# Building all expert masks ahead of the staging loop in a decoder kernel with a sorted mixture of experts

## The chip, the cores and the metric

One core of a Trainium2 chip runs the whole program. The metric is the device time of one execution in microseconds, taken as the median of several runs. The core has five instruction streams that meet only at semaphores: TensorE (PE in the rows, with its weight loads as PEld), VectorE (DVE), ScalarE (ACT), GpSimd (POOL) and SyncE (SP, transfers only). A `q` behind an engine's name marks work of that engine's instruction queue itself: table loads into registers, address arithmetic, branches.

## The reference, cut to what matters

The program is one decoder layer: attention with a choice of key chunks, a cross attention, and a feed-forward with 32 experts of which each token takes one. 4 x 256 tokens of 256 features make eight tiles of 128 rows. The change lies in the feed-forward:

```python
logits = einsum('bsd,ed->bse', x, router_w)
probs = softmax(logits); top1_w = max(probs); top1_idx = argmax(probs)
w_scaled = clip(round(weight / 0.5), -1, 1) * scale[:, None]
for e in range(32):                                   # expert_masks[e]: 256 x 256 of 0 and 1
    y = einsum('bsi,oi->bso', x, w_scaled * expert_masks[e])
    out = where(top1_idx == e, y * top1_w, out)
x = x + out
```

Here x inside the loop is the normalised x, and the last line adds to the x before the normalisation.

## The kernel before

The attention part takes the first 310 us and is not touched. What follows sorts the 1024 tokens by their expert and multiplies each sorted tile only with the experts that occur in it.

**Tables.** VectorE counts tokens by expert and finds each token's place in the sorted order. From the counts it makes a table `seg_i` of 39 segments: a segment is one (sorted tile, expert) pair, and there are at most 8 + 32 - 1 of them. The table has three parts of ten rows with four entries each: the column of the result (TensorE), the expert number (TensorE), and the column of the tile (VectorE). `exp_f` holds the expert of each segment as a number. `load_row` (line 230) brings the four entries of a row into registers of one engine.

**Scatter and read-back.** GpSimd writes the token rows to a scratch tensor in sorted order with eight indirect transfers (line 354). When all have landed, SyncE and ScalarE each issue two read-backs (line 238) into `xscore`. Meanwhile TensorE turns the sorted expert numbers into columns in PSUM (line 1116) and ScalarE copies these into `expT` (lines 496 and 497): for each sorted token, along the free dimension, its expert. TensorE clears the result banks with matmuls of zeros (line 1123); they wait for the scatter.

**Ramp.** VectorE normalises the sorted rows in four pairs of tiles (line 837), TensorE transposes a pair (line 1133), ScalarE takes the high part of the transposed values (line 500) and VectorE the low part (line 843). The pairs 2 and 3 are worked in between the first products.

**Segments.** For each segment VectorE makes a mask, 1 where a token's expert is the segment's (line 855), and multiplies the tile's high and low parts with it (line 868, shown as L508 with the tiles `pp<-qs,pp`). TensorE multiplies the product with that expert's weights in four matmuls (line 1145) and adds up in PSUM. `stage` does this for a row of four segments on VectorE, `multiply` on TensorE. Four products can stand ready: `stage` waits with `tl["segment"]` for TensorE to be done with the segment four earlier. Masks lie in four places `stage_m`, one mask ahead of the product. Rows 0 and 1 are written out, rows 2 to 8 are a loop, and row 9 is written out with the finishing of tiles between its products:

```python
stage(0, True, next_pair)
sorted_lo(3)
stage(1, False)
with dve.Fori(2, SEG_ROWS - 1) as r:
    stage(r, False)
stage(SEG_ROWS - 1, False, lambda k: finish(0, 0) if k == 0 else finish(1, 2) if k == 1 else None)
```

**Tail.** `finish` scales a tile of results and adds it to the rows (lines 877 and 881), and GpSimd scatters each finished tile to the output (line 360).

Each engine's order is the order of the code; there is no planner.

Of the kernel before, what the change touches and what calls it, by code (L numbers as in the profile page):

```python
# [5 lines left out]
B, S, H = 4, 256, 256  # L6
# [5 lines left out]
P = 128  # L12
KC = H // P
TT = S // P
NT = B * TT
STEPS = NG * 2
SEGS = NT + E_N - 1
SEG_ROWS = (SEGS + 1) // 4
# [21 lines left out]
def program(nc, x, ctxT, smask, kmask, wq, wk, wv, wo, xw, ffw, ffscale, masks, tables, consts, causal, out, scratch):  # L40
# [11 lines left out]
    fp32, f32r, bf16, fp16 = mybir.dt.float32, mybir.dt.float32r, mybir.dt.bfloat16, mybir.dt.float16  # L52
    u32, i32, u8 = mybir.dt.uint32, mybir.dt.int32, mybir.dt.uint8
    ALU, ACT, AX = mybir.AluOpType, mybir.ActivationFunctionType, mybir.AxisListType

    with ExitStack() as ctx:
        def sb(name, shape, dt=fp32):
            return ctx.enter_context(nc.sbuf_tensor(name, shape, dt))
# [4 lines left out]
        def sem(name):  # L63
            return ctx.enter_context(nc.semaphore(name))
# [7 lines left out]
        for i, name in enumerate(SLICES):  # L72
# [12 lines left out]
        pp = sb("pp", [P, 4, 384])  # L85
# [36 lines left out]
        sortedT = qs[:, :, :, :, :].rearrange("p a b c s -> p (a b c s)").bitcast(fp16).rearrange("p (x k n) -> p x k n", x=2, k=KC)  # L122
        expT = values[:, :, :].rearrange("p t n -> p (t n)").bitcast(fp16)[:, 0:NT * P]
        stage_x = pp[:, :, :].rearrange("p a n -> p (a n)")[:, 0:4 * H].bitcast(fp16).rearrange("p (s x k n) -> p s x k n", s=4, x=2, k=KC)
        stage_m = pp[:, :, :].rearrange("p a n -> p (a n)")[:, 4 * H:4 * H + 2 * P].bitcast(fp16).rearrange("p (s n) -> p s n", s=4)
        weighted = spill[:, :].rearrange("p (i n) -> p i n", i=NT)


# [32 lines left out]
        proj = banks[:, 0:2]  # L161
        sc = banks[:, 2:6]
        ot = banks[:, 6]
        y_flat = banks[:, 7]
# [30 lines left out]
        tl = {n: sem("tl_" + n) for n in ("onehot", "counts", "chain", "places", "scattered", "tokens", "row_experts", "normed", "transposed",  # L195
                                          "sortedT", "expert_columns", "expT", "zeros", "tables", "segment", "masked", "staged", "sortedT_hi", "scaled", "finished", "written")}
# [13 lines left out]
        def need(eng, s, n):  # L210

            if not isinstance(n, int) or n > 0:
                eng.wait_ge(s, n)
# [14 lines left out]
        def load_row(engine, table, r):  # L228

            return nc.values_load_multi_w_load_instructions(  # L230
                seg_i[0:1, table, bass.ds(4 * r, 4)], engines=[engine], min_val=0, max_val=((NT - 1) * H, E_N - 1, (NT - 1) * P)[table],
                skip_runtime_bounds_check_because="a tile is a count of at most NT - 1 edges, and an expert lies below E_N as the last edge does")[1]
# [3 lines left out]
        def read_back(eng, m):  # L236

            eng.dma_start(xscore[:, 2 * m:2 * m + 2, :], scratch[2 * m * P:2 * (m + 1) * P].rearrange("(i p) n -> p i n", p=P)).then_inc(back[m], 16)
# [128 lines left out]
        def _(act):  # L367
# [95 lines left out]
            def post_act(p, l):  # L463
                if l == 3:
                    act.wait_ge(cross_max_ready, p + 1)
                    for t in range(TT):
                        i = nc.scalar.activation(post[:, t, :], post[:, t, :], ACT.Exp, bias=xnm[:, t:t + 1],
                                                 accum_out=xsum[:, t:t + 1])
                    i.then_inc(cross_exp_ready, 1)
                if l == 6:  # L470
                    act.wait_ge(x2T_in_bank, p + 1)
                    copy_ot(post[:, :, :].rearrange("p k s -> p (k s)"), x2T_ready)
                if l == 7:
                    act.wait_ge(expert_ready, p + 1)
                    for t in range(TT):
                        i = nc.scalar.activation(logit[:, t, :], logit[:, t, :], ACT.Exp, bias=lnm[:, t:t + 1],
                                                 accum_out=lsum[:, t:t + 1])
                    i.then_inc(logit_exp_ready, 1)
# [10 lines left out]
            for l in range(STEPS):  # L489
                post_act(B - 1, l)  # L490

            act.wait_ge(tl["scattered"], 16 * NT)
            for m in range(1, NT // 2, 2):
                read_back(act, m)
            act.wait_ge(tl["expert_columns"], 1)
            nc.scalar.activation(expT[:, 0:4 * P], proj[:, 0], ACT.Copy)
            nc.scalar.activation(expT[:, 4 * P:NT * P], y_flat, ACT.Copy).then_inc(tl["expT"], 1)
            for m in range(NT // 2):
                act.wait_ge(tl["transposed"], m + 1)
                nc.scalar.activation(sortedT[:, 0, :, 2 * m * P:2 * (m + 1) * P],  # L500
# [5 lines left out]
        def _(dve):  # L506
            def tt(out_, a, b_, op):
                return nc.vector.tensor_tensor(out_, a, b_, op)  # L508
# [317 lines left out]
            exp_f = small[:, 80:80 + SEGS]  # L826
# [5 lines left out]
            def normalise(i):  # L832

                dve.wait_ge(back[i // 2], 16)
                if i > 3:
                    dve.wait_ge(tl["transposed"], i // 2 - 1)
                nc.vector.tensor_scalar((xnrow, post)[(i // 2) % 2][:, i % 2, :], xscore[:, i, 0:H], xscore[:, i, 259:260], xscore[:, i, 260:261],
                                        ALU.subtract, ALU.mult).then_inc(tl["normed"], 1)

            def sorted_lo(m):  # L840

                dve.wait_ge(tl["sortedT_hi"], m + 1)
                nc.vector.scalar_tensor_tensor(sortedT[:, 1, :, 2 * m * P:2 * (m + 1) * P],
                                               (ot[:, :] if m % 2 == 0 else y_flat).rearrange("p (k s) -> p k s", k=KC), XN_UNIT,
                                               sortedT[:, 0, :, 2 * m * P:2 * (m + 1) * P],
                                               ALU.mult, ALU.subtract).then_inc(tl["sortedT"], 1)

            def stage(r, first, between=None):

                cols = load_row(mybir.EngineType.DVE, 2, r)  # L850
                begin = 1 if first else 0

                def mask(k):
                    j = 4 * r + k - 1
                    nc.vector.tensor_scalar(stage_m[:, k], expT[:, bass.ds(cols[k], P)], exp_f[:, bass.ds(j, 1)], None,
                                            ALU.is_equal).then_inc(tl["masked"], 1)
                if first:
                    dve.wait_ge(tl["expT"], 1)
                mask(begin)
                for k in range(begin, 4):  # L860
                    j = 4 * r + k - 1
                    if k < 3:
                        mask(k + 1)
                    if isinstance(j, int) and j < NT:
                        dve.wait_ge(tl["sortedT"], j // 2 + 1)
                    need(dve, tl["segment"], j - 3)
                    dve.wait_ge(tl["masked"], j + 1)
                    tt(stage_x[:, k].rearrange("p x k n -> p (x k) n"), sortedT[:, :, :, bass.ds(cols[k], P)].rearrange("p x k n -> p (x k) n"),
                       stage_m[:, k].unsqueeze(1).to_broadcast([P, 2 * KC, P]), ALU.mult).then_inc(tl["staged"], 1)
                    if between and k < 3:  # L870
                        between(k)

# [10 lines left out]
            def normalise_pair(m):  # L883
                normalise(2 * m)
                normalise(2 * m + 1)
            normalise_pair(0)
            normalise_pair(1)
            sorted_lo(0)
            dve.wait_ge(tl["tables"], 2)

            def next_pair(k):
                normalise_pair(k + 1)
                sorted_lo(k)
# [3 lines that stand above are left out]
            nc.vector.tensor_copy(tok_u[:, :], xscore[:, :, 258]).then_inc(tl["tokens"], 1)  # L897
            with dve.Fori(2, SEG_ROWS - 1) as r:
                stage(r, False)
# [316 lines left out]
```

## Time and profile before

| | |
|---|---|
| median of 3 runs | 388.57 us (386.82 to 388.65) |
| the profiled execution | 387.19 us |
| its span, first to last instruction | 385.4 us |
| busy: TensorE, VectorE, ScalarE, GpSimd | 297.5, 255.1, 226.0, 187.6 us |
| mean granted clock of TensorE | 0.926 |

The busy times are of the whole program. The part that the change touches is the last 60 us, and there the stretches have different limits, so it is read stretch by stretch. Times in the rows are from the start of the span. In the profile an engine's row counts as busy only with work of the engine itself; what its queue does in between is seen as idle time that "issue" ends.

### The profile page before, as it was taken

The page shows a single profiled execution, that of the slowest core. Times are in us where ns is not written, and L with a number is a line of the kernel's source. Part 1 is how long each engine was busy: PE and PEld are TensorE (multiplying, and loading weights), DVE is VectorE, ACT ScalarE, POOL GpSimd, SP SyncE. Part 2 cuts the span into 40 slices and gives each one's busy share as a digit, 9 for nine tenths or more (in the row PEclk, how much of TensorE's full clock was granted, in tenths as well). Part 3 has the DMA queues.
Part 4 walks back from the last instruction along what each step waited for, and adds up shares of the span by engine and source line. Part 5 has one row for each costly group of instructions (what it writes and reads, how often), then busy time and mean ns, then how long its engine had stood idle before and what let it go on. Part 6 is the DMA issues. An engine that isn't in the chain of part 4 may idle for free.

```text
span 385.4 us, 7044 instructions
## 1 busy us (share of the span) xinstructions
PE 297.5 (77%) x2029; PEld 257.9 (67%) x2031; DVE 255.1 (66%) x901; ACT 226.0 (59%) x617; POOL 187.6 (49%) x192
## 2 busy tenths in 40 slices
PE   1997996799999788999978899997878134267740
PEld 0676895789888777988877798986767123045530
DVE  3677678655567787576769768685775538078890
ACT  3777978387686949768694976869566100120000
POOL 4566657465468646455864655586530013400044
PEclk9999999699999999999999999999989755678995
DMA  8991050606000000000000000000000001310011
GB/s 256 387 291 21 2 109 1 111 1 111 0 2 3 1 0 3 0 0 0 0 0 0 0 2 0 3 1 2 0 0 3 0 0 38 120 70 0 0 41 68
DMA packets 6250, 15.85 MB, mean 41 GB/s; under 512 B 784, under 2 KB 3024, under 8 KB 6224
## 3 DMA queue, kind: packets, MB, share of 16 engines
q0 software_dynamic: 2192, 7.15, 8.2%
q1 hardware_dynamic: 3184, 7.36, 5.4%
q10 hardware_dynamic: 848, 1.03, 0.8%
q8 instruction: 12, 0.20, 0.2%
q14 instruction: 14, 0.11, 0.1%
HBM read 17.60 MB, written 2.13 MB: 51 GB/s over the span
## 4 chain that ended last, share of the span: by engine, by line
DVE 33%; PE 31%; ACT 16%; issue 12%; POOL 4%; DMA 2%; DVEq 1%; ACTq 0%; POOLq 0%
PE banks L963 5%; ACT pp L435 5%; PE banks L1145 4%; PE banks L998 4%; ACT oT_hi L377 3%; PE banks L1009 3%; ACT pp L433 3%; DVE banks L644 3%; DVE post L551 3%; DVE small L640 3%; PE banks L969 2%; PE banks L980 2%; DVE xnrow L551 2%; DVE oT_lo L508 2%; DVE small L543 2%
## 5 line engine op out<-in xcount | busy, mean ns | idle before, releaser
L277 POOL TENSOR_TENSOR qs<-qs,tab_sb 128x512 f32<-128x512 f32 (+1 forms) x48 | 53.7, 1119 | 45.7 <-ACT qs L384 45.7
L998 PE MATMUL banks<-pp,values 128*128 128x256 f32 x128 | 40.9, 401 | 12.3 <-ACT pp L428 11.1
L280 POOL TENSOR_TENSOR qs<-qs 128x512 f32<-128x512 f32 x32 | 41.8, 1305 | 17.5 <-DVE qs L508 13.9
L383 ACT ACTIVATE qs<-banks 64x512 f32<-64x512 f32 (+1 forms) x48 | 25.1, 524 | 31.4 <-PE banks L963 25.3
L980 PE MATMUL banks<-kt,qs 128*128 128x264 f32 x128 | 42.5, 414 | 0.0
L328 POOL TENSOR_TENSOR experts<-experts,tern_h 128x512 f16<-128x512 f16 (+1 forms) x32 | 40.0, 1254 | 1.8 <-DVE tern_h L618 1.8
L1009 PE MATMUL banks<-w_hi,oT_hi 128*128 128x256 f32 x128 | 39.3, 307 | 1.9 <-DVE oT_lo L508 1.9
L433 ACT ACTIVATE pp<-banks,small 128x128 f32<-128x128 f32 x64 | 23.5, 367 | 24.7 <-DVE small L644 24.2
L1009 PE MATMUL banks<-w_lo,oT_hi 128*128 128x256 f32 x128 | 36.4, 284 | 0.0
L1009 PE MATMUL banks<-w_hi,oT_lo 128*128 128x256 f32 x128 | 36.3, 283 | 0.0
L650 DVE RECIPROCAL small<-small 128x4 f32<-128x4 f32 x32 | 5.7, 178 | 41.0 <-ACT pp L435 41.0
L450 ACT ACTIVATE pp<-pp,small 128x256 f32<-128x256 f32 x64 | 32.6, 510 | 0.0
L508 DVE TENSOR_TENSOR oT_lo<-banks,oT_hi 128x512 fp32r<-128x512 f32 x32 | 22.1, 692 | 15.7 <-ACT oT_hi L377 15.7
L989 PE MATMUL banks<-con_all,pp 128*128 128x128 f32 x192 | 28.0, 284 | 5.6 <-ACT pp L450 5.4
L998 PEld LDWEIGHTS banks<-pp,values 128*128 128x128 f32 x128 | 19.5, 192 | 17.0 <-ACT pp L428 14.1
L435 ACT ACTIVATE pp<-banks,small 128x256 f32<-128x256 f32 x64 | 30.5, 476 | 0.0
L644 DVE CUSTOM_DVE_ANT_1 banks<-banks,small 128x256 f32<-128x256 f32 x64 | 26.1, 449 | 5.8 <-DVE small L640 5.8
L1145 PE MATMUL banks<-experts,pp 128*128 x156 | 21.9, 294 | 9.9 <-DVE pp L508 9.5
L269 POOL TENSOR_TENSOR small<-small,con_all 128x2 f32<-128x2 f32 x12 | 2.4, 196 | 52.9 <-DVE small L546 52.9
L963 PE MATMUL banks<-xnT_hi,w_hi 128*128 128x256 f32 x128 | 27.5, 297 | 0.6 <-issue 0.6
L360 POOL DMA_INDIRECT out_dram<-xscore,tok_u x8 | 8.7, 1081 | 39.3 <-DVE xscore L508 38.4
L989 PEld LDWEIGHTS banks<-con_all,pp 128*128 128x128 f32 x192 | 22.6, 147 | 7.3 <-ACT pp L450 7.3
(172 smaller groups left out, 909.2 us busy)
## 6 DMA issues: line engine op xcount, KB each, us to landing
experts<-in_masks_dram POOLq DMA_DIRECT2D x8, 512.0 KB, 6.2
experts<-in_wq_dram SPq DMA_DIRECT2D x4, 512.0 KB, 12.8
experts<-in_wo_dram SPq DMA_DIRECT2D x2, 512.0 KB, 12.4
spill<-in_wo_dram SPq DMA_DIRECT2D x2, 512.0 KB, 11.9
rows<-in_x_dram SPq DMA_DIRECT2D x1, 768.0 KB, 13.4
xscore<-scratch_rows SPq DMA_DIRECT2D x2, 264.0 KB, 3.6
xscore<-scratch_rows ACTq DMA_DIRECT2D x2, 264.0 KB, 4.0
experts<-in_wk_dram SPq DMA_DIRECT2D x1, 512.0 KB, 4.5
```

The lines of the kernel that those rows point to most:

```text
L277: nc.gpsimd.tensor_tensor(sw, sw, (sin_sb if width == 1 else sinq_sb)[:, :].unsqueeze(1).to_broadcast([P, width, S]), ALU.mult).then_inc(s ...
L280: nc.gpsimd.tensor_tensor(dst, dst, sw, ALU.add).then_inc(rotation_done, 1)
L328: nc.gpsimd.tensor_tensor(e_ap, e_ap, tern_h[:, :], ALU.mult).then_inc(experts_ready, 1)
L433: nc.scalar.activation(probs[:, h, 0:P], sc[:, 2 * q + h, 0:P], ACT.Exp, bias=nm[q][:, h:h + 1], scale=-1.0, accum_out=sums[q][:, h:h + 1])
L435: last_i = nc.scalar.activation(probs[:, h, P:384], sc[:, 2 * q + h, P:384], ACT.Exp, bias=nm[q][:, 2 + h:3 + h], scale=-1.0, accum_out=su ...
L644: i = nc.vector.tensor_tensor_reduce(out=view, in0=view, in1=selb[:, h].unsqueeze(2).to_broadcast([P, NCH, CHUNK]), scale=1.0, scalar=3.0e ...
L963: i = mm(proj[:, bk, h * S:(h + 1) * S], w(f"Q{g}", a)[:, kc * 512 + hh * D:kc * 512 + (hh + 1) * D], (xnT_hi if c == 0 else xnT_lo)[:, kc ...
L980: mm(bk[:, P:P + S + NCH], qt[:, q, h, P:S], kt[:, g % 2, :], start=True, stop=False)
L989: i = nc.tensor.transpose(sc[:, 2 * q + h, n * P:(n + 1) * P], probs[:, h, n * P:(n + 1) * P], id_sb[:, :])
L998: mm(ot[:, h * S:(h + 1) * S], values[:, 0, g * D:(g + 1) * D], pT[:, h, 0:S], start=True, stop=False)
L1009: i = mm(y[:, t, :], (oT_hi, oT_lo)[a][:, h, t * P:(t + 1) * P], w(f"O{l // 2}", c)[:, hh * H:(hh + 1) * H], start=(l == 0 and h == 0 and ...
L1145: i = mm(sums_flat[:, bass.ds(cols[k], H)], stage_x[:, k, part, kc, :], experts[:, bass.ds(exs[k], 1), kc, :].rearrange("p a n -> p (a n)" ...
```

## The change

All masks are built in a loop of their own, `masks_of_row`, which VectorE runs after the tables and before it normalises the first rows. `stage_m` becomes a buffer of 39 masks instead of four, and a mask is written and read at a computed index. `stage` keeps only the masked product; its wait for its own mask becomes one wait for all 39 ahead of row 0. On ScalarE the copies into `expT` stand before the wait for the scatter instead of behind it.

```diff
-        stage_m = pp[...][:, 4 * H:4 * H + 2 * P].bitcast(fp16).rearrange("p (s n) -> p s n", s=4)
+        stage_m = sb("stage_m", [P, SEGS, P], fp16)
...
+            act.wait_ge(tl["expert_columns"], 1)
+            nc.scalar.activation(expT[:, 0:4 * P], proj[:, 0], ACT.Copy)
+            nc.scalar.activation(expT[:, 4 * P:NT * P], y_flat, ACT.Copy).then_inc(tl["expT"], 1)
             act.wait_ge(tl["scattered"], 16 * NT)
             for m in range(1, NT // 2, 2):
                 read_back(act, m)
-            act.wait_ge(tl["expert_columns"], 1)
-            nc.scalar.activation(expT[:, 0:4 * P], proj[:, 0], ACT.Copy)
-            nc.scalar.activation(expT[:, 4 * P:NT * P], y_flat, ACT.Copy).then_inc(tl["expT"], 1)
...
+            def masks_of_row(r, first):
+                cols = load_row(mybir.EngineType.DVE, 2, r)
+                for k in range(1 if first else 0, 4):
+                    j = 4 * r + k - 1
+                    nc.vector.tensor_scalar(stage_m[:, bass.ds(j, 1), :].rearrange("p a n -> p (a n)"), expT[:, bass.ds(cols[k], P)], exp_f[:, bass.ds(j, 1)], None,
+                                            ALU.is_equal).then_inc(tl["masked"], 1)
...
             def stage(r, first, between=None):
                 cols = load_row(mybir.EngineType.DVE, 2, r)
-                begin = 1 if first else 0
-                def mask(k):
-                    j = 4 * r + k - 1
-                    nc.vector.tensor_scalar(stage_m[:, k], expT[:, bass.ds(cols[k], P)], exp_f[:, bass.ds(j, 1)], None,
-                                            ALU.is_equal).then_inc(tl["masked"], 1)
-                if first:
-                    dve.wait_ge(tl["expT"], 1)
-                mask(begin)
-                for k in range(begin, 4):
+                for k in range(1 if first else 0, 4):
                     j = 4 * r + k - 1
-                    if k < 3:
-                        mask(k + 1)
                     if isinstance(j, int) and j < NT:
                         dve.wait_ge(tl["sortedT"], j // 2 + 1)
                     need(dve, tl["segment"], j - 3)
-                    dve.wait_ge(tl["masked"], j + 1)
                     tt(stage_x[:, k]..., sortedT[...],
-                       stage_m[:, k].unsqueeze(1).to_broadcast([P, 2 * KC, P]), ALU.mult).then_inc(tl["staged"], 1)
+                       stage_m[:, bass.ds(j, 1), :]....to_broadcast([P, 2 * KC, P]), ALU.mult).then_inc(tl["staged"], 1)
...
+            dve.wait_ge(tl["tables"], 2)
+            dve.wait_ge(tl["expT"], 1)
+            masks_of_row(0, True)
+            with dve.Fori(1, SEG_ROWS) as r:
+                masks_of_row(r, False)
             normalise_pair(0)
             normalise_pair(1)
             sorted_lo(0)
-            dve.wait_ge(tl["tables"], 2)
+            dve.wait_ge(tl["masked"], SEGS)
```

What this does to the order is seen in three places. On ScalarE, behind the last exponential of the router (L476); L493 and L494 are the copies into `expT` (named `values`, whose space it uses), L238 the read-backs:

```order
 L476 ACTIVATE small<-small 128x32 [waits expert_ready]
 L476 ACTIVATE small<-small 128x32
+L493 ACTIVATE values<-banks 128x512 [waits tl_expert_columns]
+L494 ACTIVATE values<-banks 128x512
 L238 DMA xscore<-scratch_rows 128x2x264 [waits tl_scattered]
 L238 DMA xscore<-scratch_rows 128x2x264
-L496 ACTIVATE values<-banks 128x512 [waits tl_expert_columns]
-L497 ACTIVATE values<-banks 128x512
 L500 ACTIVATE qs<-banks 128x2x256 [waits tl_transposed] x4
```

The copies no longer stand behind the read-backs and their wait.

On VectorE, the loop over rows 1 to 9 of the new mask loop, which stands between the tables and the first normalise (L837). ISA is an address instruction of the queue, TENSOR_LOAD the load of a table row:

```order
+L885 ISA
+L230 TENSOR_LOAD seg_i
+L853 ISA x2
+L853 TENSOR_SCALAR stage_m<-values,small 128x128
+L853 ISA
+L853 TENSOR_SCALAR stage_m<-values,small 128x128
+L853 ISA x2
+L853 TENSOR_SCALAR stage_m<-values,small 128x128
+L853 ISA x2
+L853 TENSOR_SCALAR stage_m<-values,small 128x128
+L885 REGISTER_ALU
+L885 COMPARE_AND_BRANCH
```

Four masks have seven address instructions between them; in the old staging loop a mask had one each.

On VectorE, the first staged product, behind the low part of the first pair (L843):

```order
 L843 SCALAR_TENSOR_TENSOR qs<-banks,qs 128x2x256 [waits tl_sortedT_hi]
-L230 TENSOR_LOAD seg_i [waits tl_tables]
-L855 ISA [waits tl_expT]
-L855 TENSOR_SCALAR pp<-values,small 128x128
-L855 ISA
-L855 TENSOR_SCALAR pp<-values,small 128x128
-L508 REGISTER_ALU [waits tl_masked,tl_sortedT]
-L508 TENSOR_TENSOR pp<-qs,pp 128x512
+L230 TENSOR_LOAD seg_i [waits tl_masked]
+L508 ISA [waits tl_sortedT]
+L508 TENSOR_TENSOR pp<-qs,stage_m 128x512
```

Two masks are gone from between the low part and the product.

## Rows read from the trace of the kernel before

**Rows 1.** Three stretches: busy time (and instructions) by engine, granted clock, DMA.

```profile
core 0: us, PE busy (x) PEld busy (x) DVE busy (x) ACT busy (x) POOL busy (x), PEclk, DMA share, GB/s
326.50:337.70 11.20, 3.70 (x13) 1.83 (x12) 0.00 (x0) 1.09 (x2) 5.09 (x6) 0.65 0.39 128
338.30:341.60 3.30, 1.30 (x8) 0.84 (x8) 2.44 (x8) 1.19 (x2) 0.00 (x0) 1.00 0.20 69
341.60:347.60 6.00, 4.23 (x20) 2.94 (x20) 4.93 (x15) 1.19 (x2) 0.00 (x0) 0.72 0.01 4
```

**Rows 2.** Timeline, 320 to 338 us: start, duration, engine, instruction, idle before and releaser.

```profile
323.83 3.78 PE L1116 MATMUL banks<-con_all,small 128*128 128x128 f32 x16 [3.30 <-DVE small L815]
...
329.63 0.96 POOL L354 DMA_INDIRECT scratch_rows<-rows,slot_u  x1 [0.30 <-issue]
...
332.16 0.96 POOL L354 DMA_INDIRECT scratch_rows<-rows,slot_u  x1 [0.30 <-issue]
...
335.10 3.19 PE L1123 MATMUL banks<-bias_x,id_bf 128*128 128x512 bf16 x7 [7.50 <-DMA scratch_rows<-rows,slot_u]
...
335.63 0.60 ACT L496 ACTIVATE values<-banks 128x512 f16<-128x512 f32 x1 [16.35 <-issue]
...
336.13 0.59 ACT L497 ACTIVATE values<-banks 128x512 f16<-128x512 f32 x1
...
337.73 0.73 DVE L837 TENSOR_SCALAR xnrow<-xscore 128x256 f32<-128x256 f32 x2 [11.27 <-DMA xscore<-scratch_rows]
```

**Rows 3.** Timeline of the ramp, 338 to 348 us.

```profile
338.52 0.66 PE L1133 MATMUL banks<-con_all,xnrow 128*128 128x128 f32 x4 [0.23 <-DVE xnrow L837]
...
340.62 0.42 DVE L855 TENSOR_SCALAR pp<-values,small 128x128 f16 x2
...
341.69 1.02 PE L1145 MATMUL banks<-experts,pp 128*128 x4 [1.87 <-DVE pp L508]
...
342.50 1.06 PE L1133 MATMUL banks<-con_all,xnrow 128*128 128x128 f32 x4
...
346.57 0.41 DVE L855 TENSOR_SCALAR pp<-values,small 128x128 f16 x2
...
347.61 2.88 PE L1145 MATMUL banks<-experts,pp 128*128 x16 [1.56 <-DVE pp L508]
```

**Rows 4.** Timeline of the segment loop, TensorE: rows 3, 4 and 9 begin.

```profile
353.46 1.96 PE L1145 MATMUL banks<-experts,pp 128*128 x16 [0.27 <-issue]
...
356.27 1.93 PE L1145 MATMUL banks<-experts,pp 128*128 x16 [0.85 <-DVE pp L508]
...
370.29 1.08 PE L1145 MATMUL banks<-experts,pp 128*128 x8 [0.87 <-DVE pp L508]
```

**Rows 5.** Timeline of the segment loop, VectorE: one pass and the next one's start.

```profile
353.18 0.75 DVE L508 TENSOR_TENSOR pp<-qs,pp 128x512 f16<-128x512 f16 x2
...
354.33 0.42 DVE L855 TENSOR_SCALAR pp<-values,small 128x128 f16 x2 [0.40 <-issue]
354.78 0.42 DVE L508 TENSOR_TENSOR pp<-qs,pp 128x512 f16<-128x512 f16 x1
...
356.90 0.42 DVE L855 TENSOR_SCALAR pp<-values,small 128x128 f16 x2 [0.37 <-issue]
```

**Rows 6.** Timeline of the tail, GpSimd: the first two output scatters.

```profile
370.31 0.96 POOL L360 DMA_INDIRECT out_dram<-xscore,tok_u  x1 [37.20 <-DVE xscore L508]
371.58 1.55 POOL L360 DMA_INDIRECT out_dram<-xscore,tok_u  x1 [0.30 <-DVE xscore L508]
```

**Rows 7.** VectorE's queue: ns min/median/max, first and last start; one loop turn, L855 whole.

```profile
L898 DVEq ALU_OP  x1: 40/40/40, 353.4 to 353.4; - x1
L898 DVEq FUSED_REGOPS  x1: 85/85/85, 353.7 to 353.7; - x1
L230 DVEq TENSOR_LOAD <-seg_i x1: 346/346/346, 353.8 to 353.8; - x1
L855 DVEq FUSED_REGOPS  x39: 46/80/93, 340.5 to 370.8; - x39
L855 DVE TENSOR_SCALAR pp<-values,small x39: 245/249/255, 340.6 to 371.4; 128x128 f16 x39
```

More of the change, by code:

```diff
@@ L124, in program @@
         stage_x = pp[:, :, :].rearrange("p a n -> p (a n)")[:, 0:4 * H].bitcast(fp16).rearrange("p (s x k n) -> p s x k n", s=4, x=2, k=KC)
-        stage_m = pp[:, :, :].rearrange("p a n -> p (a n)")[:, 4 * H:4 * H + 2 * P].bitcast(fp16).rearrange("p (s n) -> p s n", s=4)
+        stage_m = sb("stage_m", [P, SEGS, P], fp16)
         weighted = spill[:, :].rearrange("p (i n) -> p i n", i=NT)
@@ L866, in stage @@
                     need(dve, tl["segment"], j - 3)
-                    dve.wait_ge(tl["masked"], j + 1)
                     tt(stage_x[:, k].rearrange("p x k n -> p (x k) n"), sortedT[:, :, :, bass.ds(cols[k], P)].rearrange("p x k n -> p (x k) n"),
-                       stage_m[:, k].unsqueeze(1).to_broadcast([P, 2 * KC, P]), ALU.mult).then_inc(tl["staged"], 1)
+                       stage_m[:, bass.ds(j, 1), :].rearrange("p a n -> p (a n)").unsqueeze(1).to_broadcast([P, 2 * KC, P]), ALU.mult).then_inc(tl["staged"], 1)
                     if between and k < 3:
```

## The prediction

> **What bounds the kernel now.** I read the stages by engine first, then the timeline of the end of the program, then the records of VectorE's instruction queue. The change touches only the last 60 us, so I looked for what each stretch of that end waits for.
>
> From 326.5 to 337.7 us VectorE has nothing to do [rows 1]. It waits 11.27 us for the scattered rows to come back, which it normalises from 337.73 [rows 2]. What ends last there is the chain of eight scatters on GpSimd, one every 1.27 us, the last at 332.16, and behind it the read-back. The expert columns that the masks compare lie in PSUM at 323.83 + 3.78 = 327.61; ScalarE copies them only at 335.63 because its queue holds the wait for the scatter in front of them [rows 2].
>
> Then comes a ramp: normalise, transposes, ScalarE's copy, the low part, two masks at 340.62, the first staged product, the first expert matmul at 341.69 [rows 3]. VectorE and TensorE take turns there until row 1 of the segment table begins on TensorE at 347.61. In the ramp a mask that stands in front of a product counts in full.
>
> From row 3 on it is TensorE that sets the pace: its rows start at 353.46 and six rows later at 370.29, 2.805 us each, though only 1.96 of them is matmul [rows 4]. VectorE's pass takes 354.33 to 356.90, 2.57 us [rows 5]; its first product of that pass ends at 355.20 and TensorE takes it at 356.27 [rows 4, 5]. The row names VectorE's product as what ended TensorE's 0.85 of idle time, but that product had been done for 1.07 us: the gap is TensorE's own turnaround. So VectorE is ahead, and masks removed from this loop free nothing on the path. The tail is eight output scatters on GpSimd that follow each other from 370.31 [rows 6].
>
> **The change, part by part.**
> *ScalarE.* The two copies into expT move in front of the wait for the scatter. They take 336.13 + 0.59 - 335.63 = 1.09 us [rows 2], so expT is ready at about 327.61 + 1.09 + 0.05 = 328.75. ScalarE is idle there and is free again long before it issues its two read-backs at the scatter's end, so these don't move. Cost nothing, gain nothing by itself.
>
> *Masks.* All 39 go into a loop of ten passes (the first with three) on VectorE, ahead of the first normalise. VectorE's queue is in order, so nothing of the ramp can start until the last mask has been handed out. The window that hides them is 328.75 to 337.73, 9.0 us. The 39 masks by themselves would fit: two of them start 0.17 apart (0.42 for both, 0.25 for one) [rows 5, 7], 39 x 0.17 = 6.6 us.
>
> But a pass also has queue work, and in a loop of masks little stands beside it. In the old loop the queue adds to the loop counter at 353.4, takes up the new pass at 353.7, loads the table row at 353.8 in 346 ns, computes the address, and the first mask starts at 354.33 [rows 5, 7]. That is 0.93 us from counter to first mask; only 0.40 of it shows as idle time, since the last two products of the pass before, from 353.18, still ran beside it. In the new loop the masks are handed out before and nothing covers it. Then the addresses: a mask's destination is now stage_m at a computed index, and the order of the program shows two address instructions in front of three of the four masks, one in front of the other. Such an instruction takes 46 to 93 ns, median 80 [rows 7], and I give the additional one 0.10 with its gap. So a pass is 0.93 + 0.10 to the first mask, then 0.17 for the mask with one address instruction and 0.27 for each of the two with two: **1.74 us**.
>
> Pass 0 needs no turnaround: 0.63 from loop start to mask (353.7 to 354.33) and two masks more, 0.97 together, so it ends at 329.7. Nine passes are 15.7, less 0.2 for the first entry without a branch back, plus 0.2 to leave the loop: the first normalise starts at about **345.4** instead of 337.73, **7.7 us later**. Bounds of a pass: 1.55 with the shortest address instructions, 1.90 with the longest; that gives a delay of 6.0 to 9.1. The far lower bound has only the visible idle time beside the masks' spacing, 0.40 + 4 x 0.17 = 1.08, and a delay of 1.8.
>
> By the Trainium skill (Perfetto Trace Analysis, section Per-engine timelines) an instruction of the queue alone is reported by its execution, with fetch, decoding and the push of its semaphore left out. If that weren't so, the durations alone would make a pass near the far lower bound; the starts at 353.4 and 354.33 agree with the rule.
>
> *What comes back in the ramp.* The two masks in front of the first product, 0.42, and the two in front of row 1's first product, 0.42 [rows 3], are gone; their load and addresses run beside the low part in front. That is 0.8 to 0.9 by the first row of the loop if TensorE is as fast as now. It may not be: the four transposes at 338.52 took 0.66 after TensorE had just run its clearing matmuls, the four at 342.50 took 1.06 [rows 3]; the granted clock was 1.00 (2.4 GHz) in the stretch of the first and 0.72 on average, part of it at 1.2 GHz, in that of the second [rows 1]. In the changed kernel the clearing matmuls stay at 335.10 [rows 2], because they wait for the scatter, and TensorE then idles some 8 us before the first transposes. I take these at the slow rate, 0.4 back of the 0.9: gain 0.4 to 0.9, taken 0.45. Rows 1 and 2 take 5.85 together (347.61 to 353.46) and come down to twice TensorE's 2.805 at best: 0 to 0.24, taken 0.1. In the last row two masks of 0.17 lie between the finishing steps: 0 to 0.3, since GpSimd's output chain sets the end, taken 0.15. Gain 0.7 in sum, bounds 0.4 to 1.4.
>
> *The scatter beside the masks.* Three scatters (329.63 to 332.16) are now issued while VectorE works. One output scatter took 1.55 instead of 0.96 where VectorE was busy beside it [rows 6]. Three times 0.59 would bring the rows 1.8 us later, at 339.5, still before 345.4: nothing, while the mask loop is the later of the two.
>
> **Sum.** 7.7 - 0.7 = +7.0 us. The profiled execution took 387.19 us, so 394.2. That execution lies 1.4 under the median 388.57 of the runs (386.82 to 388.65), against which it would be 395.6. I take the middle, **394.9 us**.
>
> **Rivals.**
> *Hidden masks, faster.* If a queue with nothing in front of it turns a pass round in 0.88 us or less, the loop ends before the rows arrive and the gain of the ramp stays: 387.2 - 0.7 = 386.5 to 387.9, with 1.4 of gain 385.8. It decides at a pass of 0.97, where delay and gain cancel. For it: the masks fit at 0.17. Against: the table load alone is 0.35, the counter-to-mask stretch 0.93. 5%.
> *A cheaper pass.* Pass of 1.08 to 1.45, the queue overlapping load and addresses better than the old loop shows: delay 1.8 to 5.1, net +0.3 to +4.4, 388 to 392. 10%.
> *VectorE held up by GpSimd.* A mask that has to stand aside while a scatter is generated: at most three times 0.96 = 2.9 us more, so +9.9 and 397.1 to 398.5. Nothing in rows 2 to 6 shows VectorE stretched beside a scatter. The Trainium skill (SBUF — State Buffer, section SBUF: two separate sides) says that VectorE, in certain fast modes, and GpSimd hold a shared port exclusively, whoever starts first, and that descriptors written by GpSimd then wait; the 1.55 beside 0.96 agrees with one direction of it. 10%.
> *TensorE slow through the ramp.* The idle 8 us leave TensorE at the low level for the first rows of segments too, 1.5 us more: near 396.4. 5%.
>
> **How the numbers follow.** The forecast, masks ending 6.0 to 9.1 us late, has 70% and by itself spans 392 to 397. The range 391.4 to 397.6 holds it, the slow TensorE, the top of the cheaper pass and half of the hold-up, some 8 in 10. A measurement here tells about 0.5%, 1.9 us, from no change. Faster: the hidden masks, 0.05. Within: the low end of the cheaper pass, 0.04. Slower: the rest, 0.91.
>
> **What the profile after would show.** Masks on VectorE from about 329.3 in ten groups 1.7 us apart, with idle gaps between groups that nothing but issue ends; the first normalise at about 345 with its rows landed long before; expT copied at 327.7; the read-backs unmoved; in the ramp no mask; TensorE's rows still 2.8 us apart; VectorE's product loop shorter and waiting for TensorE. I am wrong if groups are under 1 us apart, or if the normalise still waits for the read-back.

## The result and the profile after

The changed kernel takes 395.08 us (median of 4 runs, 394.24 to 395.16) against 388.54 us of the kernel before on the same chip (4 runs): a ratio of 1.0174, 95% interval 1.0142 to 1.0206, so 1.4 to 2.1% slower. The profiled execution took 395.16 us, its span is 393.4 us.

That span is 8.0 us longer than the one of before, but 1.05 us of this arise ahead of the change: the expert columns start at 324.88 instead of 323.83 [rows 2], after an attention part in which the granted clock was low in three more places. The code there is the same, and in the profiled executions of the kernels below these columns start anywhere from 323.81 to 326.04. For a comparison of times, 1.05 is therefore taken off those of after.

The expert columns on TensorE, then ScalarE, VectorE and the read-back, in the timeline (the answer to [rows 2]):

```profile
324.88 3.78 PE L1117 MATMUL banks<-con_all,small 128*128 128x128 f32 x16 [3.30 <-DVE small L815]
...
328.70 0.60 ACT L493 ACTIVATE values<-banks 128x512 f16<-128x512 f32 x1 [8.36 <-PE banks L1117]
329.19 0.59 ACT L494 ACTIVATE values<-banks 128x512 f16<-128x512 f32 x1
...
330.65 0.58 DVE L853 TENSOR_SCALAR stage_m<-values,small 128x128 f16 x3 [3.13 <-ACT values L494]
331.79 1.11 DVE L853 TENSOR_SCALAR stage_m<-values,small  x4 [0.56 <-issue]
...
333.57 0.95 DVE L853 TENSOR_SCALAR stage_m<-values,small  x4 [0.67 <-issue]
...
335.45 0.95 DVE L853 TENSOR_SCALAR stage_m<-values,small  x4 [0.93 <-issue]
335.65 0.89 SPq L238 DMA_DIRECT2D xscore<-scratch_rows  x2
...
337.15 0.95 DVE L853 TENSOR_SCALAR stage_m<-values,small  x4 [0.76 <-issue]
...
345.69 0.94 DVE L853 TENSOR_SCALAR stage_m<-values,small  x4 [0.76 <-issue]
346.58 0.74 DVE L837 TENSOR_SCALAR xnrow<-xscore 128x256 f32<-128x256 f32 x2
```

The masks come in ten groups, and nothing ends the 0.76 us between two groups but issue: VectorE's queue is at work on a table load and addresses, and the engine has no instruction. From 335.45 to 345.69 six passes take 10.24 us, 1.71 each. The normalise has lost its releaser: in [rows 2] the read-back ended its wait, now it follows the last mask directly. It starts 10.93 us after SyncE issued the read-back. In the kernel before, whose normalise starts at 337.73 [rows 2], that is 3.13:

```profile
334.60 0.89 SPq L238 DMA_DIRECT2D xscore<-scratch_rows  x2
```

So VectorE is **7.80 us** late there (10.93 - 3.13). In the experiments below where the normalise waits for the read-back it starts 2.95 to 3.03 after the issue.

Three stretches by engine: the scatter's end, the rest of the masks, the ramp (the answer to [rows 1]):

```profile
327.60:338.80 11.20, 3.71 (x12) 1.78 (x12) 4.47 (x19) 1.08 (x2) 5.04 (x6) 0.50 0.39 129
338.80:346.50 7.70, 0.54 (x2) 0.00 (x0) 4.51 (x20) 0.00 (x0) 0.00 (x0) 0.50 0.16 58
346.50:356.00 9.50, 6.19 (x28) 4.57 (x28) 6.98 (x18) 2.39 (x4) 0.00 (x0) 0.60 0.01 3
```

From 338.8 to 346.5 VectorE works almost alone (TensorE has 0.54 us left of its clearing matmuls), and it is busy in 4.51 of 7.70 us. TensorE's granted clock is 0.50 (1.2 GHz) there and 0.60 on average in the ramp.

TensorE and VectorE in the ramp and the segment loop, and the first output scatters (the answer to [rows 3 to 6]):

```profile
347.37 1.11 PE L1134 MATMUL banks<-con_all,xnrow 128*128 128x128 f32 x4 [8.03 <-DVE xnrow L837]
...
349.99 0.42 DVE L508 TENSOR_TENSOR pp<-qs,stage_m 128x512 f16<-128x512 f16 x1
...
350.59 1.03 PE L1146 MATMUL banks<-experts,pp 128*128 x4 [1.25 <-DVE pp L508]
...
356.05 1.93 PE L1146 MATMUL banks<-experts,pp 128*128 x16 [1.08 <-DVE pp L508]
...
362.53 1.74 DVE L508 TENSOR_TENSOR pp<-qs,stage_m 128x512 f16 x4 [1.07 <-PE banks L1146]
...
378.56 1.06 PE L1146 MATMUL banks<-experts,pp 128*128 x8 [0.85 <-DVE pp L508]
378.62 0.96 POOL L360 DMA_INDIRECT out_dram<-xscore,tok_u  x1 [44.45 <-DVE xscore L508]
...
379.88 1.23 POOL L360 DMA_INDIRECT out_dram<-xscore,tok_u  x1 [0.30 <-DVE xscore L508]
```

From the normalise to row 1 on TensorE it is 9.47 us, before 337.73 to 347.61, 9.88 [rows 2, 3]: 0.41 came back. From row 1 to row 9 it is 22.51 us, before 22.68 [rows 3, 4]: 0.17. From row 9 to the end of the span 14.84, before 385.4 - 370.29 = 15.11: 0.27. Together 0.85. TensorE's rows are still some 2.8 us apart (22.51 / 8); what the loop lost in masks, VectorE now spends waiting for TensorE (1.07 us a pass). So on the path 7.80 - 0.85 = +6.95 us, and the medians differ by 6.54.

VectorE's queue over two passes of the mask loop (the answer to [rows 7]; columns as there):

```profile
L885 DVEq ALU_OP  x3: 40/40/40, 343.0 to 346.4; - x3
L885 DVEq COMPARE_BRANCH  x3: 50/56/56, 343.1 to 346.5; - x3
L885 DVEq FUSED_REGOPS  x2: 85/85/85, 343.2 to 344.9; - x2
L230 DVEq TENSOR_LOAD <-seg_i x2: 343/344/345, 343.4 to 345.1; - x2
L853 DVEq FUSED_REGOPS  x18: 65/93/93, 342.5 to 346.3; - x18
```

By the records' starts, a pass begins 0.40 us after the last mask with the load (in between counter, branch and the row's address), the load takes 0.34, two mask addresses 0.27; then the masks follow 0.17, 0.26 and 0.26 apart: 1.01 + 0.69 = 1.70.

### The profile page after: what moved, and what is told of

Same layout as the page of the kernel before. It is cut to its first block, busy times and chain, and to the rows that moved or that the text cites. A ratio compares the mean times of both kernels' runs of the same rounds, so it can differ in the third digit from the quotient of the medians.

```text
span 393.4 us, 7067 instructions
## 1 busy us (share of the span) xinstructions
PE 301.5 (77%) x2029; PEld 261.8 (67%) x2031; DVE 257.8 (66%) x901; ACT 226.1 (57%) x617; POOL 186.0 (47%) x192
## 3 DMA queue, kind: packets, MB, share of 16 engines
q10 hardware_dynamic: 848, 1.03, 0.8%
## 4 chain that ended last, share of the span: by engine, by line
PE 32%; DVE 32%; ACT 17%; issue 12%; DVEq 3%; POOL 2%; DMA 1%; ACTq 0%; POOLq 0%
PE banks L964 5%; PE banks L999 5%; ACT pp L435 4%; PE banks L1146 4%; ACT oT_hi L377 3%; PE banks L1010 3%; DVE post L551 3%; ACT pp L433 3%; DVE banks L644 3%; DVE small L640 2%; DVE pp L508 2%; PE banks L970 2%; PE banks L981 2%; PE banks L1000 2%; DVE oT_lo L508 2%
## 5 line engine op out<-in xcount | busy, mean ns | idle before, releaser
L277 POOL TENSOR_TENSOR qs<-qs,tab_sb 128x512 f32<-128x512 f32 (+1 forms) x48 | 52.7, 1097 | 46.7 <-ACT qs L384 46.7
L999 PE MATMUL banks<-pp,values 128*128 128x256 f32 x128 | 42.2, 412 | 12.7 <-ACT pp L428 11.5
L981 PE MATMUL banks<-kt,qs 128*128 128x264 f32 x128 | 44.2, 428 | 0.0
L979 PE MATMUL banks<-kt,qs 128*128 128x128 f32 x128 | 28.1, 303 | 0.0
L1146 PE MATMUL banks<-experts,pp 128*128 x156 | 20.3, 281 | 10.0 <-DVE pp L508 10.0
```

The lines of the kernel that those rows point to most:

```text
L277: nc.gpsimd.tensor_tensor(sw, sw, (sin_sb if width == 1 else sinq_sb)[:, :].unsqueeze(1).to_broadcast([P, width, S]), ALU.mult).then_inc(s ...
L981: mm(bk[:, P:P + S + NCH], qt[:, q, h, P:S], kt[:, g % 2, :], start=True, stop=False)
L999: mm(ot[:, h * S:(h + 1) * S], values[:, 0, g * D:(g + 1) * D], pT[:, h, 0:S], start=True, stop=False)
L1146: i = mm(sums_flat[:, bass.ds(cols[k], H)], stage_x[:, k, part, kc, :], experts[:, bass.ds(exs[k], 1), kc, :].rearrange("p a n -> p (a n)" ...
```

## The experiments

The theory on record: the delay is work of VectorE's queue, which is in order and which a loop over masks leaves uncovered. The rivals: the masks' own work is too long there (39 of them, or masks held up by the scatters beside them); the moved copies or read-backs do it; TensorE's low clock in the ramp does it. The median of the kernel before, in the runs that these share, is 387.9 us.

**The same 39 masks without a loop.**

```diff
-            masks_of_row(0, True)
-            with dve.Fori(1, SEG_ROWS) as r:
-                masks_of_row(r, False)
+            for r in range(SEG_ROWS):
+                masks_of_row(r, r == 0)
```

> The changed kernel with the mask loop written out: the same 39 masks with the same sizes, but no branch, and one address instruction for a mask instead of up to two, as destination and expert number stand at fixed places. Theory A (the queue's work in a pass sets the pace): a row is one table load, 0.35 us, and four times about 0.13 us, so 0.9 instead of 1.71; the first normalise starts some 9.3 us after expT instead of 16.8, within 0.5 us of the rows' landing; the time falls by about 7.4 us against the changed kernel, to 387.2 to 388, and lies 0.5 to 1 us under the kernel before. Theory B (the masks' own work on VectorE, or its port shared with GpSimd's scatter, sets the pace): the masks are the same and lie denser beside the scatter, so little changes: 394 to 395.

Measured: 386.84 us (10 runs, 386.26 to 388.45), ratio 0.9976 (0.9956 to 0.9996). The 8 us are gone, with all masks and all ten table loads still ahead of the normalise. VectorE in the timeline, and the mask addresses in its queue from 334 to 338.8 us:

```profile
330.12 0.59 DVE L853 TENSOR_SCALAR stage_m<-values,small 128x128 f16 x3 [3.13 <-ACT values L494]
331.01 1.59 DVE L853 TENSOR_SCALAR stage_m<-values,small 128x128 f16 x8 [0.30 <-issue]
333.07 1.60 DVE L853 TENSOR_SCALAR stage_m<-values,small 128x128 f16 x8 [0.47 <-issue]
334.83 4.13 DVE L853 TENSOR_SCALAR stage_m<-values,small 128x128 f16 x20 [0.16 <-issue]
338.87 0.73 DVE L837 TENSOR_SCALAR xnrow<-xscore 128x256 f32<-128x256 f32 x2
...
L853 DVEq FUSED_REGOPS  x22: 46/46/46, 334.1 to 338.5; - x22
```

Twenty masks stand without a gap in 4.13 us, 0.83 for a row where the loop takes 1.71. By the records' starts the masks of a row are 0.165 apart, and 0.35 after the last one the next row's first begins: the table load still counts, but next to nothing else does. Without the loop's variable the destinations are constants, so there is one address instruction of 46 ns a mask; the loop has seven of up to 93 ns for four masks. The normalise follows expT by 9.61 us instead of 16.80. It starts 3.54 after the read-back's issue, so even here the masks end some 0.4 us late. About as much was lost beside the scatters: the two rows from 331.01 took 2.06 us instead of 1.7, with a gap of 0.47 ahead of 333.07, in which a scatter starts (332.73).

**The copies alone.** Of the change, only the order on ScalarE:

```diff
-            act.wait_ge(tl["scattered"], 16 * NT)
-            for m in range(1, NT // 2, 2):
-                read_back(act, m)
             act.wait_ge(tl["expert_columns"], 1)
             nc.scalar.activation(expT[:, 0:4 * P], proj[:, 0], ACT.Copy)
             nc.scalar.activation(expT[:, 4 * P:NT * P], y_flat, ACT.Copy).then_inc(tl["expT"], 1)
+            act.wait_ge(tl["scattered"], 16 * NT)
+            for m in range(1, NT // 2, 2):
+                read_back(act, m)
```

> The kernel before with ScalarE's two copies moved in front of the wait for the scatter, and nothing else. Theory A: expT is ready 8 us earlier, nobody uses it earlier, no change: 387.5 to 388.5. If the copies delayed the read-backs on the same queue, the first normalise would start later than 11.4 us after the tables and the time would rise.

Measured: 387.57 us, ratio 0.9998 (0.9978 to 1.0017). The normalise waits for the read-back as before:

```profile
339.79 0.73 DVE L837 TENSOR_SCALAR xnrow<-xscore 128x256 f32<-128x256 f32 x2 [11.14 <-DMA xscore<-scratch_rows]
```

**A loop of three passes, and of six.** In the kernel before, with the copies moved as above, the masks of the first rows are built ahead of the normalise by row 0 and a loop, into a buffer at a computed index as in the change; the rest stays in the staging loop. EARLY is 4 in the one and 7 in the other:

```diff
+        early_m = sb("early_m", [P, 4 * EARLY, P], fp16)
...
+            early_masks(0)
+            with dve.Fori(1, EARLY) as r:
+                early_masks(r)
             normalise_pair(0)
...
-            with dve.Fori(2, SEG_ROWS - 1) as r:
+            for r in range(2, EARLY):
+                stage(r, False)
+            with dve.Fori(EARLY, SEG_ROWS - 1) as r:
                 stage(r, False)
```

> The new mask loop cut to three passes (rows 1 to 3; with row 0 fifteen masks), the masks of rows 4 to 9 left in the staging loop. Theory A: the loop is not harmful in itself, only where it is longer than the wait: it ends 1.3 + 3 x 1.71 + 0.1 = 6.5 us after expT, before the rows land, so the time is that of the version with rows 0 and 1 early, 385.8, or up to 387 where TensorE runs the ramp at the low clock. If a loop with branches and computed addresses in front of the normalise cost by itself, 388 or more.

> The new mask loop cut to six passes (rows 1 to 6), the masks of rows 7 to 9 left in the staging loop. Theory A: it ends 1.3 + 6 x 1.71 + 0.1 = 11.7 us after expT, 2.7 us after the rows land; less the 0.4 to 0.9 us of the ramp the time is 1.8 to 2.3 us above the kernel before, 389.7 to 390.3, on a line with the three passes (no delay) and the nine (7.8 us). If it were the masks' own time or GpSimd's scatter beside them, six passes would be no slower than the kernel before, as 27 masks take 27 x 0.17 = 4.6 us.

Measured: three passes 386.07 us, ratio 0.9948 (0.9929 to 0.9967); six passes 389.56 us, ratio 1.0051 (1.0031 to 1.0071). VectorE and SyncE's issue, with three passes and then with six:

```profile
335.04 0.94 DVE L855 TENSOR_SCALAR early_m<-values,small  x4 [0.94 <-issue]
...
338.17 0.73 DVE L839 TENSOR_SCALAR xnrow<-xscore 128x256 f32<-128x256 f32 x2 [2.19 <-DMA xscore<-scratch_rows]
```

```profile
335.24 0.90 SPq L240 DMA_DIRECT2D xscore<-scratch_rows  x2
...
340.18 0.94 DVE L855 TENSOR_SCALAR early_m<-values,small  x4 [0.76 <-issue]
341.07 0.73 DVE L839 TENSOR_SCALAR xnrow<-xscore 128x256 f32<-128x256 f32 x2
```

With three passes the rows still come last, by 2.19 us, and the loop costs nothing. With six the normalise stands behind the loop, 11.66 us after expT and 5.83 after the issue: 2.7 late. Nine passes were 7.8 late: three more for 5.1 us, 1.70 each. With three passes the same rate would end the masks 2.4 us early, and the wait there is 2.19. So once the window is full, each further pass costs its 1.7 us.

**Two rows and three rows a pass.** The loop of the change with fewer branches:

```diff
-            with dve.Fori(1, SEG_ROWS) as r:
-                masks_of_row(r, False)
+            masks_of_row(1, False)
+            with dve.Fori(1, SEG_ROWS // 2) as h:
+                masks_of_row(h * 2, False)
+                masks_of_row(h * 2 + 1, False)
```

```diff
-            with dve.Fori(1, SEG_ROWS) as r:
-                masks_of_row(r, False)
+            with dve.Fori(0, 3) as h:
+                for i in range(3):
+                    masks_of_row(h * 3 + (1 + i), False)
```

> The changed kernel with rows 0 and 1 of the masks written out and then four loop passes of two rows each: half the branches, the same loads and nearly the same address instructions in the loop. Theory A: a pass of two rows is twice 1.71 less one turnaround (about 0.35 from counter to the address of the next load), 3.07; four of them, plus 1.05 and 0.91 for the written-out rows, make 14.2 us instead of 16.8, so 2.6 us less than the changed kernel, about 392.5. Theory B: no change, 395. A third reading, that the branches alone cost (a fetch that the rows don't show): half of the 7.8 us of delay, about 391.

> The changed kernel with three rows of masks in a loop pass, three passes behind row 0. Two rows a pass had saved only 0.5 us: the gap behind the branch had grown from 0.12 to 0.27 us and a gap of some 0.12 had come up inside the pass. If both gaps come with the length of the loop's body, a pass of three rows costs about 3 x 1.71 = 5.1 again, the loop is no shorter, and the first normalise stands 16.2 to 16.8 us behind expT. If the turnaround alone were the saving, as expected for two rows, a pass is 3 x 1.71 less twice 0.35, 4.4, and the normalise stands some 14.7 us behind expT.

Measured: two rows 395.05 us (ratio 1.0173, 1.0138 to 1.0209), the same as the change; three rows 395.44 us in a single run (the kernel before beside it: 388.42). The expectation of the first is missed by 2.5 us. VectorE with two rows a pass, two passes, and with three rows, the first row of two passes:

```profile
337.92 1.05 DVE L853 TENSOR_SCALAR stage_m<-values,small  x4 [0.99 <-issue]
...
339.49 0.95 DVE L853 TENSOR_SCALAR stage_m<-values,small  x4 [0.51 <-issue]
...
341.35 1.05 DVE L853 TENSOR_SCALAR stage_m<-values,small  x4 [0.92 <-issue]
...
342.91 0.94 DVE L853 TENSOR_SCALAR stage_m<-values,small  x4 [0.51 <-issue]
```

```profile
338.04 0.95 DVE L853 TENSOR_SCALAR stage_m<-values,small  x4 [1.05 <-issue]
...
342.99 0.95 DVE L853 TENSOR_SCALAR stage_m<-values,small  x4 [0.99 <-issue]
```

A pass of two is 341.35 - 337.92 = 3.43 us, twice 1.71. From the last mask of a row to the first of the next (a mask is 0.25 long) it is 0.77 inside the pass, where the change has 1.02, but 1.16 over the branch; and one of the two rows takes 1.05 for its masks instead of 0.95, with a gap in it. So of the 0.25 saved inside, 0.14 go to the branch and 0.10 to the masks. A pass of three is 4.95 us against 5.13 for three of the change. By the records, the second load of a pass needs an address instruction of its own, and the empty time behind a branch is 0.13 us with one row a pass and 0.27 with two and with three. Why it is longer there is not shown.

**TensorE kept busy through the masks.** The change with 24 more clearing matmuls, which add zeros:

```diff
+            for i in range(24):
+                mm(banks[:, 1 + i % 5, :], id_bf[:, :], bias_x[:, :, :].rearrange("p t s -> p (t s)"), start=False, stop=False, skip_group_check=True)
```

> The changed kernel with 24 more clearing matmuls behind the eight (they add zeros to the same result banks), so that TensorE works through most of the 8 us in which it waits for the first normalise. If the ramp gave 0.4 us back because TensorE ran at the low clock, the first eight transposes fall from 1.1 to about 0.66 us for four and the time by 0.4 to 0.9 us, to 394.2 to 394.7. If the clock plays no part in the ramp, no change, 395. Slower by more than 0.3 only if the added matmuls run into the first transposes.

Measured: 395.17 us, ratio 1.0186 (1.0149 to 1.0222), which can't be told from the change. In the trace its effect is there:

```profile
339.01 5.74 PE L1126 MATMUL banks<-bias_x,id_bf 128*128 128x512 bf16 x24
347.26 0.66 PE L1136 MATMUL banks<-con_all,xnrow 128*128 128x128 f32 x4 [2.51 <-DVE xnrow L837]
...
350.84 1.06 PE L1136 MATMUL banks<-con_all,xnrow 128*128 128x128 f32 x4
```

The first transposes take 0.66 instead of 1.11 and the ramp 8.99 us instead of 9.47; the third transposes are at 1.06 again. Written out and with six passes, where the first four transposes take 0.66 too, the ramp is 8.92 and 9.02 us. So TensorE's clock is worth some 0.5 us in these traces, a fraction of what one loop of masks costs; the 394.2 to 394.7 that was expected did not come in the median.

**Only the masks of rows 0 and 1 early, written out.** The kernel before with the copies moved; the masks of the two rows that stand in the ramp are built ahead of the normalise at constant places. EARLY is 2 here; a second kernel runs over the rows 0, 1 and 9 instead.

```diff
+            for r in range(EARLY):
+                early_masks(r)
             normalise_pair(0)
```

> The kernel before with ScalarE's copies moved forward and only the seven masks of rows 0 and 1 built early, written out, into a buffer of their own; the staging loop keeps its masks. Theory A and the reading that only the ramp's masks lie on the path: they take some 2 us of the 9 us window, the normalise starts when the rows land, as before, and the ramp gains the 0.8 to 0.9 us of the two pairs of masks, with TensorE as warm as before: 387.7, and the staging loop's masks stay hidden behind TensorE. If masks in the staging loop did lie on the path, the gain would be clearly under that of the written-out version with all 39. Slower than before: only if moving work in front of the normalise costs by itself, 388.5 to 390.

> The version with rows 0 and 1 early, and the masks of the last row early too, written out: eleven masks, some 3.2 us of the 9 us window. The last row's masks stand between the finishing steps; without them a finished tile comes up to 0.3 us earlier, unless GpSimd's chain of output scatters sets the end: 0 to 0.3 us less than 385.8.

Measured: 385.78 us (12 runs, 385.19 to 387.56), ratio 0.9952 (0.9934 to 0.997), and with row 9 386.17 us, ratio 0.9948 (0.9928 to 0.9968). Both beat the kernel before by 0.5%, where 387.7 was expected of the first; in the medians row 9's masks add nothing that can be measured. VectorE's and TensorE's part of the ramp in the first of them:

```profile
329.57 0.59 DVE L855 TENSOR_SCALAR early_m<-values,small 128x128 f16 x3 [3.13 <-ACT values L496]
330.45 0.74 DVE L855 TENSOR_SCALAR early_m<-values,small 128x128 f16 x4 [0.30 <-issue]
...
337.65 0.73 DVE L839 TENSOR_SCALAR xnrow<-xscore 128x256 f32<-128x256 f32 x2 [6.46 <-DMA xscore<-scratch_rows]
...
341.72 0.66 PE L1146 MATMUL banks<-con_all,xnrow 128*128 128x128 f32 x4
...
345.82 2.00 PE L1158 MATMUL banks<-experts,pp 128*128 x16 [0.85 <-DVE pp L510]
```

The masks are done 6.46 us before the rows come. The ramp takes 8.17 us (337.65 to 345.82) instead of 9.88, so 1.71 came back, twice what the masks in it are worth; the difference stands in TensorE's work from the first expert matmuls on, the third transposes at 0.66 instead of 1.06 above all [rows 3]. TensorE kept its high clock to the end of this ramp, and in before it did not.

The second output scatter, with row 9's masks still between the finishing steps and then without them:

```profile
369.61 1.55 POOL L362 DMA_INDIRECT out_dram<-xscore,tok_u  x1 [0.31 <-DVE xscore L510]
```

```profile
371.67 1.23 POOL L362 DMA_INDIRECT out_dram<-xscore,tok_u  x1 [0.30 <-DVE xscore L510]
```

From row 9 on TensorE to the end of the span it is 15.08 us and 14.76. So the 0.3 us is there in the traces, but too small for the medians.

## Why the prediction was right

**Where the time goes.** The prediction put it on the mask loop's queue work, ahead of a normalise that had been waiting for the rows. The trace of after shows that, and two experiments settle it: the same masks without a loop give the time back, and with three, six and nine passes the normalise is 0, 2.7 and 7.8 us late. How the 0.9 us between a row of the loop and one written out divide between counter, branch, row address and the additional mask addresses is not tested one by one.

**The pass.** Predicted 1.74 us, from the counter, load and address records of the old staging loop. It is 1.71 undisturbed, with 1.01 to the first mask (predicted 1.03) and 0.69 for the rest (0.71). The far lower bound, 1.08, read the old loop's visible idle time as its cost; more than half of the turnaround was hidden under two products there, and the records of the queue told more than the idle time. By the Trainium skill (Perfetto Trace Analysis, section Per-engine timelines) a queue instruction is reported by its execution alone. The trace agrees: in the 1.01 us the records fill 40 + 56 + 85 + 344 + 93 + 65 = 683 ns, and 0.33 us lie between them.

**The delay.** Predicted 7.7 us, measured 7.80, with small errors that nearly cancel. The first masks start at 330.65 - 1.05 = 329.60 where 329.3 was predicted, since the first table load took 0.61 us and not 0.35. The passes beside the scatters took 1.78 and 1.88. Against that, each later pass was 0.03 shorter than predicted.

**The held-up VectorE** was a rival at 10%, with up to 2.9 us. It came in small: these two passes are 0.24 us longer together. One mask in each took 0.40 and 0.43 us instead of 0.25, and the table load behind the last scatter 0.51 instead of 0.34. The scatters beside masks took 0.96 each, as without them [rows 2], so the 1.8 us that the prediction allowed for them were not there. The Trainium skill (SBUF — State Buffer, section SBUF: two separate sides) has VectorE, in some modes, and GpSimd exclude each other for a whole instruction; here no mask waits for as long as a scatter's 0.96.

**What comes back.** Predicted 0.7 (0.45 in the ramp with a slow TensorE, 0.1 in rows 1 and 2, 0.15 in the tail); measured 0.41, 0.17 and 0.27, together 0.85. The tail gave more than it was taken for, and on GpSimd: the second output scatter takes 1.23 us instead of 1.55 [rows 6]. In all eleven traces it takes 1.55 or 1.56 where row 9's masks stand between VectorE's finishing steps, and 1.23 where they don't. The transposes after the idle 8 us took 1.11 and 1.06, as predicted, and keeping TensorE busy shows the other rate, 0.66. The slow TensorE as a rival (1.5 us more, into the rows of segments) did not come: row 1 already runs at 1.93.

**The copies and read-backs.** Predicted at nothing; alone they change nothing (0.9998).

**The base.** The prediction took the middle between the profiled execution and the median, 387.88, which is 0.66 under the median of before. The 7.0 us that it added are 0.46 more than the medians differ by, 6.54; the 6.95 on the path of the profile lie within the interval of that difference (5.5 to 8.0 us). So that 394.9 comes within 0.2 us of 395.08 is luck: the two errors cancel.

**What I got wrong on the way** is the price of the branch. The expectation for two rows a pass took out a share of the queue's turn for each branch saved, and got nothing. By the Trainium skill (Advanced Engine Details and Errata, section Control Flow Timing) a compare-and-branch takes about 108 ns; here its record is 56 ns, and the record decides. From the last mask to the load, 0.40 us pass. With a branch saved in every second row, nothing of these was had.

## What to carry to other kernels

Idle time of an engine is room for its instructions only if its queue can hand them out: the price of a small loop body is loads, addresses and the branch, and these are read from the queue's records, as the idle time of a loop with long instructions hides them. Before work is moved in front of a wait, count its passes against the window: three passes were free here, six were not, and written out the same work took half the time. And move only what stands on the path: without the masks of the first rows the kernel was 0.5% faster, part of it by TensorE's clock, while without those of the loop that TensorE paces its rows stayed 2.8 us apart.

## What the runs showed of the hardware that was not expected

A longer loop body did not spread the cost of the branch: with two rows a pass 1.16 us passed over the branch, with three 341.75 to 342.99, 1.24 (0.07 of it for one more address step), with one 1.02. What the queue waits for there stays open.

Taking 0.85 us of masks out of the ramp shortened it by 1.71 where TensorE's granted clock held: 8.17 us at 0.95 on average with rows 0 and 1 early, 8.26 at 0.94 with row 9 as well, against 9.37 at 0.72 with three passes, which has the same masks out. The medians, 385.78 and 386.07, don't tell these two apart, so how often the clock holds is open.

VectorE's first table load in the changed kernel took 0.61 us and the one behind the last scatter 0.51; the others in its loop took 0.34 to 0.36. Why is not shown.
